# A hybrid attention block on 8 cores: new segment orders, later fills, a padded values operand

## What was changed

The four order strings are new, with the same segments. SyncE waits for the second weights load and the second vectors load before it issues the three fills (`head_rows` into `ks`, zeros into `qs` and `ks`). The values operand `va` gets 14 columns of padding behind each tile in place of 14 behind the last, and its ones are set by two memsets in place of one.

```diff
--- before.py
+++ after.py
@@ -25,6 +25,7 @@
 
 VW = DA + 1
 PAIR_V = 3 * VW
+TILE_V = HH * PAIR_V + QUAD - 2 * VW
 LN_EPS = 1e-5
 DEN_EPS = 1e-6
 BETA_CAP = math.log(0.9999)
@@ -85,19 +86,19 @@
 
 
 PE_ORDER = (
-    "ffkkfkfkuufddkdsdykdsyyydsmsmyykdsmoomysdkyomomysyomowwyyowzzwxxxwxtwztaaxzxaxvxaxvvvxtxezxaazetaevaeaxx"
-    "aaxxeaxxvxzxvxxvxtxexaxaxaxaweaxaetveaaxxaxaexaxaxaxavaxxaxtvxxaxaaxaxavaaatevaaeavaaeaaeavveeeeee"
+    "ffkkfkfkfuddkuddysksyyydsmydmsykmodmokymsmodsoyyymosowwoyywzwzxxxwxtwaaztvwaxxzxvxaxxvvtxxezaazaeatvevxx"
+    "aeaxzxaxxaxexvxxvtxxaxaxaxaxaeaxatveaaxxeaaxxeaxavxaxeaxxaxvtvxaxaxaxaxeaavtaaeaaavaaaeaaevveeeeee"
 )
 ACT_ORDER = (
-    "nsssskkkkkkspsspsysksysmkmsomoysmomoyowowowzwzwxxxzxawaawaezxxzaaexxaaaeaaaexxaaaaeaaxxaeaaaaaaaaaxxaaaa"
-    "aeaxaaxeaaaaaaaaeeee"
+    "nsssskkkkkskpspsssykymksmsmoomsmoysooywowowzwzwxxazxwxwaaazexxzaaaeaxxaaaeaxxaeaaaaaaxxeaaaaaaeaaaxexaaa"
+    "aaaxaaeaaxaaaaaaeeee"
 )
 DVE_ORDER = (
-    "ncncccccuggcgcgguggggggkgkkgkuusgqqspupqqysysyyssmmmysyymymqmqosomommsoooqqsooomymymymymsowowywoyywywwzw"
-    "zwwzxxttzxxttzwzwxxzxzxztxtxxexettzezezexxzxxexxxxtxtxxxexxexxtwtxeezexxxxxxxettxxxxxxxxtteeeeeeeeeeee"
+    "ncncccccggcgcgggguggugkggkgkkuqqsgpusuqqysysyysmmmyyymymsmqqmomomosoposqomomomoqymyssysymoowwwyoywywywww"
+    "zwzxxzttxxtztwzwzxxzxzxztxtxxxtetezzezexxzxxexxwxxettxxxxxxxxettexxexxexzxexxetxtxxxxxxxtteeeeeeeeeeee"
 )
 POOL_ORDER = (
-    "nddnsdssmsmosmososwooowzwwzwwzmezeee"
+    "dnddsnssmmsomsoosmosowowwzwwzwzeezee"
 )
 
 
@@ -210,7 +211,7 @@
         qs = sb("qs", [P, C, HA, P], BF16)
         ks = sb("ks", [P, C, HA, P], BF16)
         zeros = sb("zeros", [P, HA * P], BF16)
-        va = sb("va", [P, C * HH * PAIR_V + QUAD - 2 * VW])
+        va = sb("va", [P, C, TILE_V])
         mrow = sb("mrow", [P, C, HA])
         mparts = sb("mparts", [P, C, 2, QUAD], BF16)
         probs_ring = sb("probs_ring", [P, RING, 4, T])
@@ -415,10 +416,10 @@
 
         def va_columns(c, g, i):
 
-            at = ((c * 2 + g // 2) * 4 + i) * PAIR_V + VW * (g % 2)
-            return va[:, at:at + QUAD]
-
-        va_pairs = va[:, 0:C * HH * PAIR_V].rearrange("p (n k e) -> p n k e", k=3, e=VW)
+            at = (g // 2 * 4 + i) * PAIR_V + VW * (g % 2)
+            return va[:, c, at:at + QUAD]
+
+        va_pairs = va[:, :, 0:HH * PAIR_V].rearrange("p c (n k e) -> p c n k e", k=3, e=VW)
 
 
         q_parts = scratch[:, 0].rearrange("c (n d) (h t) -> c n d h t", n=PARTS, h=HA)
@@ -482,6 +483,7 @@
             sp.dma_start(bcol[:, :, :].rearrange("p n r -> p (n r)"), qk_bias).then_inc(tables_in, 16)
 
 
+            sp.wait_ge(weights_in, 32)
             sp.dma_start(ks[K_MAX:, :, :, :].rearrange("p c (f h) t -> p (c f) (h t)", f=2),
                          head_rows.unsqueeze(1).broadcast_to([QUAD, C * 2, HH * P])).then_inc(rows_in, 16)
             sp.wait_ge(zeros_ready, 1)
@@ -517,9 +519,11 @@
             pool.memset(mparts[:, :, :, :], 0.0).then_inc(cleared, 1)
             pool.memset(zeros[:, :].bitcast(F32), 0.0).then_inc(zeros_ready, 1)
             pool.memset(vg[:, :], 0.0).then_inc(vg_cleared, 1)
-            pool.memset(va[:, :], 0.0).then_inc(va_cleared, 1)
+            pool.memset(va[:, :, :], 0.0).then_inc(va_cleared, 1)
             pool.wait_ge(va_cleared, 1)
-            pool.memset(va_pairs[:, :, 0:3:2, DA:DA + 1], 1.0).then_inc(va_cleared, 1)
+            for side in range(2):
+                ins = pool.memset(va_pairs[:, :, :, 2 * side, DA:DA + 1], 1.0)
+            ins.then_inc(va_cleared, 1)
             pool.wait_ge(cleared, 5)
             pool.wait_ge(consts_in, 16)
 
@@ -1374,7 +1378,7 @@
                 dve.wait_ge(product_ps[c], V_PRODUCT)
                 dve.wait_ge(va_cleared, 2)
                 for side in range(2):
-                    heads = va_pairs[:, c * HH:(c + 1) * HH, 2 * side, 0:DA].rearrange("p (g i) e -> p g i e", i=4)
+                    heads = va_pairs[:, c, :, 2 * side, 0:DA].rearrange("p (g i) e -> p g i e", i=4)
                     values = quarter(bank, 0).rearrange("p (g k i e) -> p g k i e", k=2, i=4, e=DA)[:, :, side]
                     bias = vec[:, V_V:V_V + D].rearrange("p (g k i e) -> p g k i e", g=2, k=2, i=4)[:, :, side]
                     ins = dve.tensor_tensor(heads, values, bias, ALU.add)
```

## The computation

```python
x = x + deltanet(layernorm(x))        # its own residual and layer norm inside
x = x + layernorm(x) @ sign(W).T
x = x + attention(layernorm(x))       # 16 heads of 8, causal, rotary
x = x + layernorm(x) @ sign(W).T
```

```python
q, k = elu(x @ Wq.T) + 1, elu(x @ Wk.T) + 1
beta = minimum(sigmoid(x @ Wbeta.T + bbeta) * r, 0.9999)
gate = sigmoid(x @ Wgate.T + bgate)
S = S * beta[..., None, None] + gate * outer(k, v)
z = z * beta[..., None] + gate * k
y = sum_j (q @ S) / (q @ z + 1e-6) * softmax_j(mix)
out = layernorm(x + y @ Wout.T + bout) * ln_g + ln_b
```

## Baseline

| | before |
|---|---|
| time, median of 3 (range) | 133.9 us (133.58 to 134.33) |
| the profiled execution: time, span of its slowest core | 134.12 us, 132.3 us |
| spans of the 8 cores | 126.6 to 132.3 us |
| TensorE, VectorE busy | 97.4 us (74%), 92.1 us (70%) |
| ScalarE, GpSimd busy | 62.8 us (47%), 34.2 us (26%) |
| landing of the second vectors load, issued at 3.99 us | 11.24 us later |

### One profiled run, no edit

One profiled execution on the slowest core, in us unless ns is written; L12 is line 12 of the kernel. 1 busy time (PEld: TensorE's weight loads), 2 busy tenths in 40 slices (PEclk: granted clock), 3 DMA queues, 4 the chain that ended last, 5 costly groups with the idle time before them and its releaser, 6 DMA issues.

```text
span 132.3 us, 3596 instructions; the slowest of 8 cores (126.6 to 132.3 us)
## 1 busy us (share of the span) xinstructions
PE 97.4 (74%) x1099; PEld 64.4 (49%) x1104; DVE 92.1 (70%) x279; ACT 62.8 (47%) x143; POOL 34.2 (26%) x68
## 2 busy tenths in 40 slices
PE   0039608497799879987159899926999999999832
PEld 0029205261146525665045576815647676888511
DVE  3536396799998699898737988834789699912131
ACT  3110033765127944332403777841328886899310
POOL 7400300029481538514541153030000200000101
PEclk9999975555569999999955999996899999999975
DMA  2657998510000000002442401440060000000000
GB/s 77 120 149 209 170 135 149 110 41 0 0 5 2 5 2 2 5 10 50 141 99 52 131 20 40 123 90 12 20 190 18 0 5 20 5 0 5 0 20 20
DMA packets 7147, 7.45 MB, mean 56 GB/s; under 512 B 4058, under 2 KB 5466, under 8 KB 7130
## 3 DMA queue, kind: packets, MB, share of 16 engines
q1 hardware_dynamic: 7130, 7.23, 24.7%
HBM read 4.87 MB, written 1.05 MB: 45 GB/s over the span
## 4 chain that ended last, share of the span: by engine, by line
PE 38%; DMA 19%; DVE 15%; issue 13%; SPq 8%; ACT 4%; DVEq 1%; POOL 1%; ACTq 0%; POOLq 0%
DMA vec<-vectors 8%; DMA ks<-scratch 8%; PE ps L1002 6%; PE ps L986 6%; PE ps L953 5%; PE ps L949 3%; DMA scratch<-parts 3%; PE ps L981 3%; DVE qM L454 2%; SPq L496 2%; PE ps L805 1%; PE ps L868 1%; SPq L504 1%; SPq L497 1%; SPq L500 1%
## 5 line engine op out<-in xcount | busy, mean ns | idle before, releaser
L1392 DVE TENSOR_REDUCE mrow<-ps 128x1 f32<-128x384 f32 (+3 forms) x44 | 26.3, 636 | 8.9 <-PE ps L953 8.6
L710 ACT ACTIVATE probs_ring<-ps 128x512 f32<-128x512 f32 (+1 forms) x44 | 23.2, 566 | 9.3 <-PE ps L986 8.7
L953 PE MATMUL ps<-ks,qs 128*128 128x128 bf16 (+3 forms) x64 | 17.1, 334 | 0.0
L562 POOL TENSOR_TENSOR lnv<-mv,eps 128x1 f32<-128x1 f32 x12 | 2.5, 204 | 55.9 <-DVE mv L1055 55.9
L949 PE MATMUL ps<-cbf 128*128 128x128 bf16 (+2 forms) x44 | 12.0, 272 | 5.7 <-DMA ks<-scratch 5.2
L986 PE MATMUL ps<-qs,ks 128*128 128x128 bf16 x160 | 16.0, 223 | 0.0
L986 PEld LDWEIGHTS ps<-qs,ks 128*128 128x128 bf16 x160 | 11.7, 100 | 1.5 <-issue 0.2
L1002 PE MATMUL ps<-probs_ring,va 128*32 128x128 f32 x320 | 11.8, 277 | 0.1
L981 PE MATMUL ps<-cbf 128*128 128x128 bf16 (+2 forms) x44 | 11.0, 251 | 0.3
L698 ACT ACTIVATE qs<-ps 32x512 bf16<-32x512 f32 x16 | 8.8, 584 | 1.8 <-PE ps L963 1.5
L1002 PEld LDWEIGHTS ps<-probs_ring,va 128*32 128x32 f32 x320 | 7.9, 109 | 2.4 <-issue 1.9
(11 more groups left out here) (180 smaller groups left out, 206.7 us busy)
## 6 DMA issues: line engine op xcount, KB each, us to landing
qs<-scratch SPq DMA_DIRECT2D x4, 288.0 KB
ks<-scratch SPq DMA_DIRECT2D x12, 96.0 KB
qs<-zeros SPq DMA_DIRECT2D x1, 896.0 KB
scratch<-parts SPq DMA_DIRECT2D x24, 32.0 KB
cs<-rope SPq DMA_DIRECT2D x2, 256.0 KB
ks<-head_rows SPq DMA_DIRECT2D x1, 512.0 KB
w<-weights SPq DMA_DIRECT2D x1, 384.0 KB, 7.6
ks<-zeros SPq DMA_DIRECT2D x1, 384.0 KB
```

The lines of the kernel that those rows point to most:

```text
L710: act.activation(probs(c, n * m, m), ps[:, score_bank(c, n), 0:m * (c + 1) * P].rearrange("p (m n) -> p m n", m=m), ACT.Exp, scale=SCALE). ...
L953: mm = pe.matmul(o[:, i, :].rearrange("p (c k) -> p c k", k=P), qs[:, c, h, :], ks[:, 0:c + 1, h, :], start=False, stop=True, skip_group_c ...
L1392: dve.tensor_reduce(mrow[:, c, h:h + m], ps[:, bank, 0:m * width].rearrange("p (m k) -> p m k", m=m), AX.X, ALU.max).then_inc(max_done, 1)
```

## On the chip

Run time went down by 5.0%.

The changed kernel takes 127.3 us, median of 4 runs (126.87 to 127.96), against 134.12 us (133.58 to 134.7) for the kernel before on the same chip: a ratio of 0.9495, 95% interval 0.9436 to 0.9554. The forecast was 131.9 us with a range down to 129.9 us.

What follows compares the result with a forecast made beforehand. The prediction took transfers to bound the first 16 us and a long chain through VectorE what follows; 133.9 - 3.0 (earlier gates) + 0.8 (weight set-up) + 0.2 (segments meeting in another order) = 131.9 us, range 129.9 to 134.1.

Steps and rivals of the forecast that it cites:

- the gates can start at about 14.0 us, 3.0 us earlier: Start of the kernel: with gate segments ahead of the weight set-up, the scan's chain comes 3.0 us earlier.
- The weight set-up is still paid, 0.8 us of it: Weight set-up put behind the gates: part falls into gaps of the chain, some 0.8 us does not.
- 0.2 us lost where segments meet in another order: Behind the gates: 0.2 us taken off the gain for segments that now meet in another order.
- The last tile's spill: Late in the kernel: the spill, said to end at 90.06 us, which the gain must pass through.
- a gain ahead of the spill is handed on: At the last tile's spill: an earlier spill fills TensorE's gaps from 84 to 96 us, passing on most of the gain.
- TensorE's clock, which an earlier start may shift but not remove: From 24 to 40 us: TensorE works at a granted clock of 0.54, which an earlier start may shift, not remove.
- a gain in this stretch is handed on: From 24 to 40 us: VectorE is busy 14.94 of 16 us, so a gain there is handed on.
- The fills, counted as nothing: Start of the kernel: held-back fills may bring weights in earlier; they are needed only by the maxima, long after.
- The padding and the split memset, counted as nothing: Values operand: the padding and the split memset cost nothing on the path.

## Review

### Why the prediction was wrong

The direction was right and so was the main mechanism, but the size was less than a third of what came: 2.0 us were forecast (from 133.9 to 131.9), and 6.8 us came (134.12 to 127.3). Of the 4.8 us between them, some 1.4 to 2.0 us lie in the start of the gates, 0.8 us in the set-up and some 2 us in the orders behind, as the steps below show.

**The main cause of the outcome.** VectorE works its program in order, and the first weight segment stood ahead of the gate segments. In the kernel before, the gates started at 11.99 to 17.02 us, according to when the projection vectors landed on each core, and the slowest core was the one with the latest landing (17.02 us, span 132.3 us). With the first 30 letters of VectorE's order changed and nothing else, the gates started at 10.66 to 12.59 us, and the kernel took 128.64 us against 133.16 us, ratio 0.968. That is 3.2 of the 5.05 per cent. Put back in the changed kernel, the old letters cost 2.5 of them (129.83 us, ratio 0.975).

**Step that failed first: the gates can start at about 14.0 us, 3.0 us earlier.** The 14.0 us were read as the end of a group of TensorE that computes the gate products, 10.20 + 3.75 us on core 6. That row merges 16 matmuls of one line, and both the gate products and the value products are of that line; the gates need only the first. In the changed kernel on core 0 the group began at 8.77 us and VectorE, idle until the product came, started the gates at 10.84 us, 2.1 us later, long before the group's end:

```profile
8.77 3.75 PE L740 MATMUL ps<-w,xnT 128*128 128x40 f32 x16 [1.09 <-ACT xnT L618]
...
10.84 0.32 DVE L1219 TENSOR_TENSOR gates<-ps,vec 128x160 f32<-128x160 f32 x1 [1.22 <-PE ps L740]
```

By that the product was there at some 12.3 us on core 6 before, an estimate (10.20 + 2.07), and VectorE was through with its set-up from constants at 12.46 us, so the gates could have started there at about 12.5 us. On some late cores it is this set-up that sets the start now: on core 3 of the changed kernel VectorE went from it to the gates without a pause, at 11.70 us, 2.6 us behind the group's start. The term of 3.0 us was 4.4 us on the latest core with the order alone (17.02 to 12.59 us), and 5.0 us in the full change (17.02 to 12.07 us).

**The weight set-up is still paid, 0.8 us of it: no such cost is seen.** Of the 1.6 us of set-up ahead of the gates, 1.1 us were not work. Its first instruction (`sgn_neg`, L1108) ran beside GpSimd's sum into `xb` and took 1.31 us; with that sum moved away it took 0.23 us. With VectorE's first 30 letters alone changed, the way from the gates to the end was 113.6 us, not longer than the 114.5 us of before but shorter. How much of that is the set-up fitting into gaps, and how much other instructions of VectorE that met GpSimd less, stays open.

**0.2 us lost where segments meet in another order: some 2 us were gained.** From the start of the gates to the first spill (the first store to the scratch tensor) the medians are 40.5 us before, 39.9 us with the first 30 letters alone, and 37.6 us in the full change; from the first spill to the last load of keys 37.5, 37.1 and 36.3 us; from there to the end 36.5, 36.2 and 36.9 us. So the rest of the change gives some 2.3 us ahead of the first spill and 0.8 us behind it, and the attention's tail gives 0.7 us back. Medians of parts don't add up: over the whole way it is 113.6 to 112.1 us, 1.5 us, and 1.9 us by the means of the cores. The fills' wait has no part in it: with the wait taken out of the changed kernel, the way from the gates to the end was 110.8 us. What is left are the new orders of the scan and the middle, and the padding. In that first stretch the traces show VectorE's instructions shorter for the same work: `qp` 3.1 to 1.4 us, which the first 30 letters alone left at 3.1 us. That these shorter instructions are all of the 2.3 us is argued from the traces; no run changed one of those segments alone, and the part of each stays open.

**The last tile's spill was read from the wrong row.** The load of keys that started at 83.94 us and ended at 90.06 us, taken as the last tile's, was the third tile's. The fourth's keys were asked for at 95.57 us on that core, and at 87.56 us on the slowest core after. The use made of it, that a gain ahead of the spill is handed on, held: the way behind it, to the end of the span, changed only from 36.5 to 36.9 us.

**TensorE's clock, which an earlier start may shift but not remove: open in size, and not the limit of the kernel before.** The 0.54 granted between 24 and 40 us on core 6 (close to the lower level, 1.2 GHz) was 0.83 on core 3 of the changed kernel, and over all cores it went from 0.54 to 1.00 before to 0.78 to 1.00. Core 7 of the kernel before had the full clock there (stretch and its us; busy us and count of TensorE, its weight loads, VectorE, ScalarE and GpSimd; granted clock; DMA share, GB/s):

```profile
24.00:40.00 16.00, 11.98 (x166) 5.54 (x163) 14.98 (x30) 8.02 (x20) 9.93 (x10) 1.00 0.03 8
```

and its way from the gates to the end was 126.6 - 11.99 = 114.6 us, against 132.3 - 17.02 = 115.3 us on core 6. VectorE was busy 14.98 and 14.94 of the 16 us on the two, so there VectorE set the pace, and the prediction's reading that a gain in this stretch is handed on held. In the changed kernel VectorE has room in the stretch, and there the one core with the full clock from 12 to 40 us had the shortest way from the gates to the end, 109.1 us against 110.6 to 113.0 us on the others. With the fills' wait left out it was the same for two such cores, 108.3 and 108.8 us against 109.4 to 113.5 us. Whether the clock is the cause of that no run shows.

**The fills, counted as nothing: right for the changed kernel, but not for the one before.** Alone, the wait ahead of the fills brought the gates forward by 1.5 us in the median and the time to a ratio of 0.9945. So the fills did delay the weights. It is the new order that makes the landing harmless: with it, the fills' wait moved the median start of the gates by 0.06 us.

**The padding and the split memset, counted as nothing:** no run had them alone. The traces show no cost: writing the values takes VectorE 1.4 us and the memset of the ones takes GpSimd 0.2 us in both kernels.

### What to carry to other kernels

Before moving a segment behind a late transfer, ask on every core when that transfer lands: the slowest core is the one that loses most, so taking the wait away gives more than the median core shows. An end time of a merged row is not the time at which its first product was ready; ask for its parts. And look at instructions that take several times what the same form takes elsewhere: if a neighbour on GpSimd does it, moving the neighbour can make another instruction long, so look at the whole engine after the move and not only at the one that was freed.

### What the runs showed of the hardware

A VectorE instruction beside a GpSimd instruction took three to seven times as long: `sgn_neg` (L1108), 128x128 float32 from and to SBUF, took 1.31 us beside a GpSimd sum of 1.26 us and 0.22 us without; `w<-w,wmean` (L1118), of the same shape, 1.97 us beside one of 1.89 us and 0.28 us without; one `qp` product, with both inputs in SBUF, 2.40 us and 0.68 us. Moving the GpSimd sum alone brought the first to 0.23 us on eight cores. It isn't always VectorE that gets longer: with the fills alone held back, `sgn_neg` kept its 0.22 us on one core, core 7, and the sum beside it took 1.44 us instead of 1.26 us. The Trainium skill, page "SBUF — State Buffer", section "Who interferes with whom", says that the two engines share a pair of ports, that a `tensor_scalar` in a two-port mode contends with GpSimd, as does a `tensor_tensor` with two SBUF inputs with a GpSimd instruction that reads SBUF, and that "Whoever issues first gets the shared pair for the whole instruction; the other **fully blocks** (not throttle)". The traces agree: the blocked instruction ends 0.07 us (`sgn_neg`), 0.09 us (`w<-w,wmean`, 33.32 and 33.23 us) and 0.55 us (`qp`) behind the other's end, by times that are rough on GpSimd. The recorded starts of these pairs lie 0.01 to 0.04 us apart, too close to tell which of the two issued first.

The landing of the same loads differs a lot between the cores of one execution: the second vectors load of the kernel before took 6.2 us from its issue on core 7 and 11.2 us on core 6. With the fills held back it was 5.8 to 8.9 us in the changed kernel.
